# Swapped-half rotary products in one operation, recurrence norms as two broadcast operations, and a new listing of the middle passes

**Trace summary.** One profiled execution on the slowest core, in us unless ns is written; L12 is line 12 of the kernel. 1 busy time (PEld: TensorE's weight loads), 2 busy tenths in 40 slices (PEclk: granted clock), 3 DMA queues, 4 the chain that ended last, 5 costly groups with the idle time before them and its releaser, 6 DMA issues.

```text
span 1712.8 us, 43467 instructions
## 1 busy us (share of the span) xinstructions
PE 1521.4 (89%) x14993; PEld 1034.6 (60%) x14993; DVE 1181.7 (69%) x3157; ACT 1243.4 (73%) x3735; POOL 1184.3 (69%) x1220
## 2 busy tenths in 40 slices
PE   3589998999989999899999999899998999989995
PEld 2257556665666666576656665666656656557563
DVE  3566876767776777767777677776767677765663
ACT  1267767977689677886778777797778867787782
POOL 1586777667777497666885677866877759755671
PEclk9999999999999999999999999999999999999998
DMA  3010101101110010100101001110011001010110
GB/s 117 19 23 18 29 20 33 24 17 23 29 33 17 23 33 20 32 17 20 29 20 38 17 20 26 35 24 23 20 30 35 13 21 33 20 29 14 23 29 13
DMA packets 41761, 45.27 MB, mean 26 GB/s; under 512 B 7586, under 2 KB 26572, under 8 KB 41548
## 3 DMA queue, kind: packets, MB, share of 16 engines
q1 hardware_dynamic: 41548, 42.49, 10.4%
HBM read 8.92 MB, written 4.19 MB: 8 GB/s over the span
## 4 chain that ended last, share of the span: by engine, by line
PE 66%; DVE 13%; ACT 9%; issue 8%; POOL 4%; DMA 0%; SPq 0%; DVEq 0%; PEldq 0%; PEld 0%; ACTq 0%; POOLq 0%
PE pQ L670 11%; PE pO L778 6%; PE pT L765 6%; PE pQ L678 5%; PE pS L758 5%; PE pO L785 5%; PE pM L657 5%; PE pM L644 5%; PE pM L651 4%; ACT probs L920 3%; DVE rs L1057 3%; PE pQ L696 2%; PE pS L748 2%; PE pQ L687 2%; DVE rot L1054 2%
## 5 line engine op out<-in xcount | busy, mean ns | idle before, releaser
L1233 POOL TENSOR_TENSOR rot<-rot,rs 128x512 f32<-128x512 f32 x256 | 324.3, 1270 | 148.2 <-DVE rs L1057 148.2
L1238 POOL TENSOR_TENSOR probs<-probs,rl 128x512 f32<-128x512 f32 x256 | 266.3, 1044 | 174.8 <-DVE rl L1114 174.8
L920 ACT ACTIVATE probs<-pS,nmx 128x128 f32<-128x128 f32 x1024 | 362.1, 377 | 30.9 <-DVE nmx L1109 29.8
L1247 POOL TENSOR_TENSOR rot<-rot,rnorm 128x512 f32<-128x512 f32 x256 | 264.0, 1043 | 78.2 <-ACT rnorm L878 74.4
L670 PE MATMUL pQ<-wqkv_s,hT 128*128 128x512 f32 x512 | 270.5, 625 | 15.7 <-ACT qT L830 8.5
L1054 DVE TENSOR_TENSOR rot<-pQ,tab_c 128x512 f32<-128x512 f32 x256 | 175.6, 686 | 84.1 <-ACT sq L872 83.0
L872 ACT ACTIVATE sq<-pQ 128x512 f32<-128x512 f32 x256 | 153.1, 602 | 98.1 <-PE pQ L670 95.2
L920 ACT ACTIVATION_READ_ACCUMULATOR probs<-pS,nmx 128x1 f32 x1024 | 222.3, 217 | 0.0
L1109 DVE TENSOR_REDUCE nmx<-pS 128x4 f32<-128x512 f32 x256 | 171.9, 683 | 59.4 <-PE pS L758 58.3
L1057 DVE TENSOR_TENSOR rs<-pQ,tab_s 128x256 f32<-128x256 f32 x512 | 190.9, 415 | 0.0
L830 ACT ACTIVATE probsT<-pT 128x512 f32<-128x512 f32 x256 | 154.0, 601 | 40.2 <-PE pT L765 38.7
(11 more groups left out here) (129 smaller groups left out, 3054.4 us busy)
## 6 DMA issues: line engine op xcount, KB each, us to landing
v_even<-v_odd SPq DMA_DIRECT2D x224, 128.0 KB, 2.2
xin<-in_L_attn_x_dram SPq DMA_DIRECT2D x17, 256.0 KB, 3.2
out_dram<-outb SPq DMA_DIRECT2D x16, 256.0 KB, 2.6
wqkv_s<-in_L_ffn_wqkv_dram SPq DMA_DIRECT2D x2, 768.0 KB
cst<-const_dram SPq DMA_DIRECT2D x1, 960.0 KB, 4.6
w_s<-in_L_ffn_w_dram SPq DMA_DIRECT2D x2, 341.0 KB
wo_s<-in_L_ffn_wo_dram SPq DMA_DIRECT2D x2, 256.0 KB
w_s<-in_L_ffn_w_dram SPq DMA_DIRECT2D x4, 64.0 KB
```

The costliest lines, as they stand in the source:

```text
L920: last = activation(probs[:, (n - 1) % 2, h, :], pS[:, (n - 1) % 2, h * P:(h + 1) * P], ACT.Exp, bias=nmx[:, (n - 1) % 2, h:h + 1], accum_ ...
L1233: g.tensor_tensor(rot[:, slot, a, :], rot[:, slot, a, :], rs[:, slot, a, :], ALU.add).then_inc(s_rope_add, 1)
L1238: g.tensor_tensor(pair, pair, rl[:, (n - 1) % 2, :].unsqueeze(2).to_broadcast([P, 4, P]), ALU.mult).then_inc(s_p_norm, 1)
L1247: g.tensor_tensor(x, x, scale, ALU.mult).then_inc(s_qk_scale, 1)
```

**Timings so far.**

| what | before |
|---|---|
| median of three runs | 1712.63 us (1711.51 to 1712.63) |
| the profiled execution's own time | 1714.6 us |
| its span | 1712.8 us |
| granted TensorE clock | 0.992 of full |
| TensorE (PE) busy | 1521.4 us, 89% |
| VectorE (DVE) busy | 1181.7 us, 69% |
| ScalarE (ACT) busy | 1243.4 us, 73% |
| GpSimd (POOL) busy | 1184.3 us, 69% |

**Task.**

```python
x = x + _layernorm(ssd(_layernorm(x), W_xproj, dt_bias, A_log, D))
h = _layernorm(x)
for l in range(2):
    h = layer(h, ...)
x = x + _layernorm(h)

def layer(x, ...):                      # 8 heads of 64, window 64
    q, k, v = split(shift_token(x) @ wqkv, 3)
    q, k = l2norm(q) * q_scale, l2norm(k) * k_scale
    q = q * cos * scale + rotate_half(q) * sin * scale    # rotate_half(x) = [-x2, x1]
    k = k * cos / scale + rotate_half(k) * sin / scale
    x = x + local_attention(q, k, v) @ wo                 # own window and the one before, causal
    h = _layernorm(shift_token(x)) * ln_g + ln_b
    a, g = split(h @ w1 + b1, 2)
    return x + (a * gelu(g)) @ w2 + b2
```

**Patch.** In the rotation, the product with the sine table was two operations, one for each half of a head; it is now one over the whole width, which reads the projection with the halves of each head swapped. In the recurrence's norm, four operations (one for each block of tokens, each a subtraction and a product with per-partition scalars) become two over all four blocks: a subtraction of the broadcast mean, and a product with the broadcast reciprocal deviation, with a link (a wait for the engine's own write) between them. The order of the middle passes is listed anew; the orders of the first and the last pass stay.

```diff
--- before.py
+++ after.py
@@ -164,41 +164,41 @@
-    321, 0, 426, 318, 427, 1, 428, 2, 429, 430, 5, 320, 433, 319, 3, 322, 4, 9, 6, 431, 434, 437, 432, 438, 14,
-    10, 323, 445, 324, 435, 7, 449, 15, 16, 325, 8, 11, 439, 12, 444, 326, 327, 13, 446, 19, 450, 17, 23, 18,
-    436, 328, 440, 330, 20, 441, 447, 26, 451, 31, 21, 453, 442, 22, 27, 329, 32, 448, 331, 28, 24, 454, 25, 33,
-    461, 34, 443, 36, 462, 332, 463, 29, 334, 37, 464, 35, 455, 465, 466, 30, 38, 467, 452, 48, 469, 457, 333,
...
-    747, 316, 423, 742, 749, 745, 750, 751, 317, 424, 752, 753, 425, 726,
+    321, 0, 426, 318, 1, 427, 428, 2, 320, 3, 429, 5, 433, 430, 431, 4, 319, 322, 6, 323, 9, 7, 324, 437, 434,
+    438, 10, 14, 435, 445, 449, 8, 15, 325, 439, 11, 16, 12, 17, 326, 327, 19, 18, 440, 432, 13, 436, 330, 446,
+    441, 26, 442, 450, 447, 20, 448, 451, 328, 27, 31, 453, 21, 23, 329, 22, 24, 32, 454, 332, 36, 33, 461, 443,
...
+    315, 742, 747, 424, 316, 750, 749, 752, 425, 751, 753, 317, 423,
...
@@ -1049,13 +1049,13 @@
                         else:
                             dve.wait_ge(s_turn_k, count.nth("turn_k", (n + 1) // 2 - 2))
                         slot, hf = ((n + 1) // 2) % 2, DH // 2
-                        x, c, o = (t.rearrange("p (h f) -> p h f", h=HEADS)
-                                   for t in (pQ[:, a, :], rot[:, slot, a, :], rs[:, slot, a, :]))
+                        x, c = (t.rearrange("p (h f) -> p h f", h=HEADS) for t in (pQ[:, a, :], rot[:, slot, a, :]))
+                        swapped, o = (t.rearrange("p (h k f) -> p h k f", h=HEADS, k=2)
+                                      for t in (pQ[:, a, :], rs[:, slot, a, :]))
+                        signed = tab_s[:, layer, m, a, :].rearrange("p (k f) -> p k f", k=2)
                         v.tensor_tensor(c, x, tab_c[:, layer, m, a, :].unsqueeze(1).to_broadcast([P, HEADS, DH]), ALU.mult)
-                        for lo, other in ((0, hf), (hf, 0)):
-                            table = tab_s[:, layer, m, a, lo:lo + hf].unsqueeze(1).to_broadcast([P, HEADS, hf])
-                            last = v.tensor_tensor(o[:, :, lo:lo + hf], x[:, :, other:other + hf], table, ALU.mult)
-                        last.then_inc(s_rope, 1)
+                        v.tensor_tensor(o, swapped[:, :, ::-1, :],
+                                        signed.unsqueeze(1).to_broadcast([P, HEADS, 2, hf]), ALU.mult).then_inc(s_rope, 1)
                     elif name == "qk_sum":
                         m = arg
                         dve.wait_ge(s_square, count.nth("square", 2 * n))
@@ -1209,9 +1209,11 @@
                         link(g.tensor_tensor(sn_r[:, n % 2, :], sn_veps[:, n % 2, :], minus_half[:, 0:BLK], ALU.pow))
                         src = {"x": xin[z], "y": y, "1": xin[z]}[kind]
                         dst = {"x": xn, "y": y, "1": xnew[z]}[kind]
-                        for m in range(BLK):
-                            last = g.tensor_scalar(dst[:, m, :], src[:, m, :], sn_mv[:, n % 2, m, 0:1],
-                                                   sn_r[:, n % 2, m:m + 1], ALU.subtract, ALU.mult)
+                        wide = [P, BLK, D]
+                        link(g.tensor_tensor(dst[:, :, :], src[:, :, :], sn_mv[:, n % 2, :, 0:1].to_broadcast(wide),
+                                             ALU.subtract))
+                        last = g.tensor_tensor(dst[:, :, :], dst[:, :, :],
+                                               sn_r[:, n % 2, :].unsqueeze(2).to_broadcast(wide), ALU.mult)
                         if kind == "y":
                             link(last)
                             last = g.tensor_tensor(xin[z][:, :, :], xin[z][:, :, :], y[:, :, :], ALU.add)
```

**Predicted.** The prediction took TensorE to bound the kernel (busy 89% of the span, 66% of the chain of waits). Savings of 9 + 3 + 3 = 15 us, plus 4 us for the new order, gave 1694 us, range 1670 to 1717.

**Effect.** The edit saved 1.5% of the run time.

The kernel takes 1688.03 us (median of four, 1687.26 to 1688.52) against 1712.63 us: a ratio of 0.9854, with a 95% interval of 0.9841 to 0.9866, or 24.6 us less. The profiled execution's span is 1686.6 us at a granted TensorE clock of 0.992, as before.

What follows compares the result with a forecast made beforehand.

Steps and rivals of the forecast that it cites:

- term for the rotation: Rotation's sine product on VectorE: one full-width operation saves 144 ns, 256 times, 37 us, of which about 9 us on the path.
- term for the new order: Six middle passes: the new order, laid on shorter VectorE work, only shifts TensorE's waits and may gain a few us, counted as 4.
- The norms' term: Recurrence's norms on GpSimd: two broadcast operations for four products, 1.0 us less, 48 times; 3 + 3 us counted.
- the 3 us of the first sequence: First sequence's three norms, before TensorE has other work: the shorter norms give about 3 us there.
- The 3 us that were spread over the rest: The other 45 norms: only 3 us counted, since all of GpSimd is only 4% of the chain of waits.
- The strongest way to slower: Six middle passes: TensorE waits for VectorE where it had work, 5 us more each, about 1728 us; slower had chance 0.20.

**Why the prediction was right, and which of its terms were not.**

The forecast was faster, 1694 us within 1670 to 1717; 1688.03 us was measured. The direction and the range held; the sum behind them did not. That the two times lie only 6 us apart is in part luck: the term for the rotation was about 6 us too large and the term for the new order about 13 us too small.

**The main cause is a pair: the new order of the middle passes together with the shorter norm on GpSimd.** The new order alone made the kernel slower, 1721.9 us (ratio to before 1.0039, 1.0026 to 1.0052). The norms alone gave 1708.3 us (0.9969). Both together gave 1693.4 us (0.9882, 0.9861 to 0.9903), so the order that costs 0.4% without the norm gains 0.9% with it. With both new operations but the old order the kernel took 1705.1 us (0.9952); the order on top of them is worth 0.9952 - 0.9854, about 17 us of the 24.6. By the traces order and norm bring 14.1 of the 19.2 us that the six middle passes gain; the rotation on top brings the other 5.1, and 0.3% of the time (0.9882 to 0.9854, with intervals that just overlap).

The six middle passes with the order alone and with order and norm (stretch and its length, then busy time and instructions of PE, PEld, DVE, ACT and POOL, the granted clock, the DMA share and GB/s). TensorE is idle for 88.6 and for 75.2 us; before it was 88.2, after all three changes 71.7.

```profile
292.00:1515.30 1223.30, 1134.66 (x11248) 772.88 (x11248) 887.20 (x2351) 939.47 (x2801) 887.88 (x911) 0.99 0.11 24
```

```profile
286.50:1486.30 1199.80, 1124.60 (x11248) 771.05 (x11248) 881.39 (x2352) 936.30 (x2801) 849.54 (x839) 1.00 0.11 25
```

**What the order does.** TensorE takes its steps in the order of the list, and the old order had it wait for ScalarE's evacuations (copies of results out of PSUM), 47.7 us in the six middle passes; after the change it is 31.4 us. One place in a middle pass of the kernel before, on TensorE (start, length, matmul, and in brackets the idle time before it and who ended it):

```profile
868.92 1.02 PE L678 MATMUL pQ<-wqkv_s,hT 128*128 128x512 f32 x2
870.72 0.63 PE L687 MATMUL pQ<-cst,rot 128*128 128x128 f32 x4 [0.78 <-ACT v_odd L830]
...
871.62 2.84 PE L657 MATMUL pM<-w_s,uT 128*128 128x128 f32 x24
874.51 0.63 PE L765 MATMUL pT<-cst,probs 128*128 128x128 f32 x4
876.03 0.34 PE L778 MATMUL pO<-probsT,v_even 128*64 128x64 f32 x4 [0.89 <-ACT probsT L830]
```

The same steps in the changed kernel:

```profile
855.38 1.13 PE L678 MATMUL pQ<-wqkv_s,hT 128*128 128x512 f32 x2
856.34 0.60 PE L765 MATMUL pT<-cst,probs 128*128 128x128 f32 x4
856.78 2.91 PE L657 MATMUL pM<-w_s,uT 128*128 128x128 f32 x24
859.53 0.60 PE L687 MATMUL pQ<-cst,rot 128*128 128x128 f32 x4
...
860.50 0.34 PE L778 MATMUL pO<-probsT,v_even 128*64 128x64 f32 x4
```

The 2.9 us of the down projection (L657) now lie behind both matmuls whose results ScalarE has to evacuate, and hide both evacuations; 1.67 us of waits are gone. In the first 420 of the 754 steps of a middle pass the new order gains 0.1 us by the traces, and in the steps behind them, where this place is, the other 3.1.

**Why it needs the norm.** With the new order TensorE arrives sooner at what GpSimd makes for it. With four operations of 0.795 us to a norm, GpSimd's queue ran without a gap for 28 us near the end of the pass, and TensorE's waits for it in the six middle passes rose from 3.7 to 21.7 us while those for ScalarE fell from 47.7 to 25.6 us: one wait was exchanged for the other. With two operations of 1.04 us the waits for GpSimd were 3.8 us. The shorter rotation on VectorE in place of the norm left 1717.7 us, 88.3 us of idle time and 23.6 us of waits for GpSimd. GpSimd is busy for 69% of the whole span, so its average did not show that it was next in line. The trace before did, read by stretch: in the last 35.3 us of a middle pass GpSimd was busy for 33.8 us, more than TensorE (31.3 us). That the order alone is slower, and not only no faster, is not explained by these waits, since TensorE's idle time did not grow; its busy time did, by 9.0 us, and in large part at half the granted clock (see the last section).

**The rotation's term: 9 us of path forecast, 2.9 us measured (1.2 to 4.4, with the rotation alone changed).** Two steps failed. In the first, the saving per rotation was taken from the durations, 2 x 415 - 686 = 144 ns. But the records of two half products overlap: the group's busy time of 190.9 us over 512 is 373 ns each, so the pair cost 746 ns and the saving is 65 ns, 16.6 us over all and not 37. The Trainium skill, Perfetto Trace Analysis, section "Optimizing Scalar/DVE Operations", says that the profiled latency of a VectorE instruction's data-access overhead is about twice the time that the engine is busy with it, since the write-acknowledgement half overlaps with the next instruction. This trace agrees that records overlap (415 ns recorded, 373 ns occupied). The other step is that a share of the chain of waits was taken for a gain. In the six middle passes, where TensorE is over 90% busy, it waited for the sine product in 8.7 of its 88.2 us of idle time, and still in 6.0 us with the rotation alone changed: these passes got 1.1 us shorter by the traces, while VectorE's busy time in them fell by 10.3 us.

**The norms' term: 6 us forecast, 5.3 us measured (3.4 to 7.4, with the norms alone changed).** The price of a norm was right (3.18 us to 2.16), and so were the 3 us of the first sequence: TensorE's wait for its first norm fell from 6.6 to 5.6 us, for the next two from 14.6 to 12.6 us. The 3 us that were spread over the rest did not come there: a middle pass took 202.2 us against 202.1. They came in the first pass. In the changed kernel they lie between 60 and 104 us: there TensorE's idle time is equal (11.25 and 11.21 us) and its busy time fell from 29.25 to 26.19 us, as the granted clock rose from 0.87 to 0.95 of full. The norms go with it: the first pass, whose order never changed, took 286.4 to 287.0 us in the four traces with the new norm and 290.8 to 294.7 us in the four with the old one, whatever the rotation and the order of the middle passes. How the norm brings the clock about is not shown.

**The order's term: 4 us, added to the others; about 17 us measured on top of them, and a loss of about 7 us without them.** The step that failed is the addition. An order and the durations that it is laid on are one thing; the three parts measured one by one (-0.17%, -0.31%, +0.39%) sum to -0.1%, and together they gave -1.46%. The forecast also laid the order on shorter VectorE work and set GpSimd aside, with 4% of the chain of waits; it was the norm on GpSimd that decided.

**The strongest way to slower** was that the new order makes TensorE wait where it had other work. That is what the order alone did, though for GpSimd and not, as named, for VectorE's rotation, and without more idle time in all.

**What to carry to other kernels.**

Where engines run fixed lists, an operation off the critical path that is made shorter may be worth almost nothing until the order is laid anew on it, and the new order may lose until the operation is shorter: time both parts alone and together before either is dropped. When the busiest engine is saturated, look stretch by stretch at which engine is next (here GpSimd, without a gap for 28 us near the end of a pass in which it is busy for 73%), since it decides whether a tighter order fits. Cost a run of back-to-back operations by the group's busy time over its count and not by one operation's duration.

**What was not expected of the hardware.**

On GpSimd a 128x512 float32 operation with two full inputs took 1.27 us and one with a broadcast input 1.04 us. The Trainium skill, GPSIMD Engine Reference, section 3.1, has about 2.6 cycles an element for a two-input operation; an estimate from that page, at the 1.2 GHz that it reckons with, is 512 x 2.6 / 1.2 = 1.11 us before dispatch, and it doesn't tell the two forms apart. The 1.27 us lie above that estimate and the 1.04 us below it.

With the new order alone, TensorE's granted clock halved for 6.6 us in one middle pass, right behind a wait of 0.99 us, and that pass took 205.3 us where its neighbour without a halving took 202.9. TensorE's idle time is 14.8 us in this pass, 15.3 us in its neighbour and 14.8 us in a middle pass before. The stretch behind the wait (0.50 is the 1.2 GHz level, 1.00 the 2.4 GHz one):

```profile
1054.80:1061.40 6.60, 6.50 (x19) 4.07 (x18) 4.12 (x12) 2.04 (x4) 3.49 (x3) 0.50 0.01 2
```

The trace of the order alone shows such halvings at this place in four of the six middle passes. The trace of order and rotation shows none there, and its six passes take 1216.3 us where those of the order alone take 1223.3 and those before 1213.9. The wait of 0.98 to 1.00 us stands in all six passes of both traces, so it does not bring a halving by itself; what does is not shown.

What the wait was for can be read from the trace. TensorE's matmul started 0.1 us behind a ScalarE evacuation, which had queued behind an operation that waited for VectorE's nz, a step of the recurrence on 128x4 values. In all six passes nz took 1.18 to 1.19 us and ended within 0.03 us of a GpSimd operation of 1.26 or 1.27 us that ran beside it. With order and norm no GpSimd operation ran beside it in any of the six: nz took 0.16 to 0.17 us, and the wait was 0.15 us or less. So a GpSimd operation seems to hold up TensorE by way of VectorE too, where the list of waits does not name it.
